# Four convolution and attention layers on eight cores: new order at image changes and in the tail

### What is the reference?

```python
x = x + _L0_conv_ref(_gn(x), L0_conv_W, L0_conv_b)            # grouped 3x3 convolution, channels and places traded
x = x + _L1_conv_ref(_gn(x), L1_conv_weight, L1_conv_bias)    # 1x1 convolution
x = x + _L2_conv_ref(_gn(x), L2_conv_w_qkv, L2_conv_w_lin, L2_conv_b_lin, 16)
x = x + _L3_conv_ref(_gn(x), L3_conv_w_qkv, L3_conv_w_lin, L3_conv_b_lin, 16)

def _L2_conv_ref(x, w_qkv, w_lin, b_lin, n_heads):            # _L3_conv_ref is the same
    ...
    q, k, v = jnp.split(qkv, 3, axis=-1)
    q = _rope(q)
    k = _rope(k)
    q = jax.nn.softmax(q, axis=-1) * scale
    k = jax.nn.softmax(k, axis=-2)
    context = jnp.einsum('bnhd,bnhe->bnde', k, v)
    o = jnp.einsum('bnhd,bnde->bnhe', q, context)
    ...

def _gn(v, G=32, eps=1e-05):                                  # mean and variance over a whole image
    g = v.reshape(B_, G, C_ // G, H_, W_)
    m = jnp.mean(g, axis=(2, 3, 4), keepdims=True)
    s = jnp.var(g, axis=(2, 3, 4), keepdims=True)
    return ((g - m) / jnp.sqrt(s + eps)).reshape(v.shape)
```

### What does the change do?

At an image change, GpSimd does divide_o(t) ahead of the power of the group norm (and not behind it); VectorE does rotate(t+1, KEY) ahead of gn_end and attention_input of the late tile, and rotate(t+1, Q) behind them; and q of tiles 8 and 12 goes to the bank SPARE, with a wait on a key rotation long done in place of the query rotation of the tile before. In the tail, context(15) comes ahead of linear(14); two keep-clock matmuls move from behind context(15) to where attend(15) had one, which has two now; VectorE spreads the second half of the last context (`spread_last`, semaphore `ctx_half`); and the last division of o is on VectorE and not on GpSimd.

```diff
--- before.py
+++ after.py
@@ -138,7 +138,7 @@
         OT = pairs[3]
 
         kv_pair = [pairs[2 if t.t == 2 else 0] for t in TILES]
-        q_bank = [banks[6] if t.t == 2 else QB for t in TILES]
+        q_bank = [banks[6] if t.t == 2 else SPARE if late_input(t) else QB for t in TILES]
         KV = [pair[:].rearrange("p (u w n) -> p u w n", u=U, w=2) for pair in kv_pair]
 
         xr_loaded = [[sem(f"xr_loaded{b}{q}") for q in range(PIECES)] for b in range(B)]
@@ -166,7 +166,7 @@
         sum_done, rsum_done, div_done = sem("sum_done"), sem("rsum_done"), sem("div_done")
         o_turned, o_rsum = sem("o_turned"), sem("o_rsum")
         kt_done, qt_done = sem("kt_done"), sem("qt_done")
-        ctx_sum, ctx_done, o_sum, o_done = sem("ctx_sum"), sem("ctx_done"), sem("o_sum"), sem("o_done")
+        ctx_half, ctx_sum, ctx_done, o_sum, o_done = sem("ctx_half"), sem("ctx_sum"), sem("ctx_done"), sem("o_sum"), sem("o_done")
         lin_done, w_done, out_done, last_out = sem("lin_done"), sem("w_done"), sem("out_done"), sem("last_out")
         last_x_done = sem("last_x_done")
         stored = [sem(f"stored{i}") for i in range(2)]
@@ -277,7 +277,10 @@
 
             def q(t):
                 pe.wait_ge(xn_dve, t.t + 1)
-                bank_free(t, rot_done[Q])
+                if late_input(t):
+                    pe.wait_ge(rot_done[KEY], t.t - 1)
+                else:
+                    bank_free(t, rot_done[Q])
                 for u in range(U):
                     for k in range(CH):
                         last = pe.matmul(q_bank[t.t][:, u * C:(u + 1) * C],
@@ -315,6 +318,8 @@
                     pe.wait_ge(rot_done[Q], 3)
                 pe.wait_ge(qt_done, t.t + 1)
                 pe.wait_ge(ctx_done, t.t + 1)
+                if t.t == LAST:
+                    pe.wait_ge(ctx_half, 1)
                 for s in range(S):
                     for tb in range(TB):
                         tok = tb * S + s
@@ -349,14 +354,10 @@
             pe.wait_ge(attn_loaded[Bs], 16 * 2)
             for t in TILES:
                 n2, p = t.t and tile(t.t + 2), tile(t.t - 1)
-                if t.t == LAST:
-                    linear(p)
                 context(t)
                 if t.t == 0:
                     keep_clock(2, banks[7])
-                if t.t == LAST:
-                    keep_clock(2)
-                elif p:
+                if p:
                     linear(p)
                 if t.t == LAST - 1:
                     keep_clock(2)
@@ -365,8 +366,10 @@
                 attend(t)
                 if t.t == 0:
                     keep_clock(3, CT)
-                elif t.t >= LAST - 1:
+                elif t.t == LAST - 1:
                     keep_clock(1)
+                elif t.t == LAST:
+                    keep_clock(2)
                 if n2:
                     kv(n2)
             linear(TILES[LAST])
@@ -440,7 +443,7 @@
                 if t.t:
                     act.wait_ge(o_sum, t.t)
                 act.wait_ge(ctx_sum, t.t + 1)
-                for cg in range(TB):
+                for cg in range(TB if t.t < LAST else TB // 2):
                     rows = slice(cg * SQ, (cg + 1) * SQ)
                     last = act.activation(C4[rows, cg, :, 0:D].rearrange("p a e b -> p a b e"),
                                           CT[rows, :].rearrange("p (s b e) -> p b s e", s=S, b=TB),
@@ -674,6 +677,17 @@
                     last = dve.transpose(QT[t.t % 2][:, :, u * HEADS:(u + 1) * HEADS, :].rearrange("p a h b -> p h a b"),
                                          QZ[t.t % 2][:, :, u:u + 2, :])
                 last.then_inc(qt_done, 1)
+
+            def spread_last():
+
+                t = TILES[LAST]
+                dve.wait_ge(o_sum, LAST)
+                dve.wait_ge(ctx_sum, LAST + 1)
+                for cg in range(TB // 2, TB):
+                    rows = slice(cg * SQ, (cg + 1) * SQ)
+                    last = dve.tensor_scalar(C4[rows, cg, :, 0:D].rearrange("p a e b -> p a b e"),
+                                             CT[rows, :].rearrange("p (s b e) -> p b s e", s=S, b=TB), SCALE, None, ALU.mult)
+                last.then_inc(ctx_half, 1)
 
             def transpose_o(t):
                 if t.t >= 2:
@@ -726,17 +740,19 @@
             peaks(second, Q)
             for t in TILES:
                 n1, n2, n3, pp = tile(t.t + 1), tile(t.t + 2), tile(t.t + 3), tile(t.t - 2)
-                if late_input(n2):
-                    gn_end(EV[A, n2.batch])
-                    attention_input(n2)
                 if n1:
                     if t.t > 1:
                         rotate(n1, KEY)
+                        if late_input(n2):
+                            gn_end(EV[A, n2.batch])
+                            attention_input(n2)
                         rotate(n1, Q)
                         transpose_v(n1)
                     if t.t:
                         peaks(n1, KEY)
                 transpose_q(t)
+                if t.t == LAST:
+                    spread_last()
                 if t.t == 0:
                     rotate(third, KEY)
                 if n1:
@@ -757,6 +773,11 @@
                     attention_input(n3)
 
             t = TILES[LAST]
+            i = LAST % 2
+            dve.wait_ge(lin_done, LAST - 1)
+            dve.wait_ge(o_rsum, LAST + 1)
+            dve.tensor_tensor(o_sb[i][:].rearrange("p e u h -> p e (u h)"), o_sums[i][:, 0:D],
+                              o_rtotal[:, i].unsqueeze(1).to_broadcast([P, D, U * HEADS]), ALU.mult).then_inc(o_done, 1)
             dve.wait_ge(lin_done, LAST + 1)
             dve.wait_ge(stored[LAST % 2], 16 * (B * TOK4 // 2 - 1))
             dve.wait_ge(last_x_done, 1)
@@ -865,9 +886,9 @@
                     if t.t:
                         each(sub, n1)
                     divide_k(n1)
+                    divide_o(t)
                     if ends(pp):
                         gn(EV[A, pp.batch])
-                divide_o(t)
             t = TILES[LAST]
             for m in range(CH):
                 last = pool.tensor_scalar(quads(last_x[:, m]), natural(X[:, t.batch, m, t.j * C:(t.j + 1) * C]),
```

### Where does the old version spend its time?

The page is one execution under the profiler, slowest core; times in us unless marked ns, Lnnn a source line. Parts: engine busy times, 40 slices in busy tenths (PEclk is TensorE's granted clock), DMA queues, the critical chain, the costliest instruction groups (busy, mean ns, idle before and its releaser), DMA issues.

```text
span 271.1 us, 7451 instructions; the slowest of 8 cores (268.4 to 271.1 us)
## 1 busy us (share of the span) xinstructions
PE 243.9 (90%) x3154; PEld 147.8 (55%) x3154; DVE 220.4 (81%) x456; ACT 141.9 (52%) x235; POOL 155.0 (57%) x146
## 2 busy tenths in 40 slices
PE   0889999999999999999997799999869999998764
PEld 0347544454555756657564556658445756655532
DVE  1693958999995599999997899999898899989311
ACT  1122030175036959568585549577456759759240
POOL 9101025143555467667665858676577778887424
PEclk9999999998888888888888688888876889999797
DMA  7944260040000000000000000000010100101102
GB/s 146 303 174 99 102 199 0 0 143 12 2 0 2 4 1 4 2 2 0 2 2 0 2 1 2 2 4 0 2 39 2 39 22 23 41 2 41 39 2 77
DMA packets 5248, 10.45 MB, mean 39 GB/s; under 512 B 736, under 2 KB 2784, under 8 KB 5216
## 3 DMA queue, kind: packets, MB, share of 16 engines
q1 hardware_dynamic: 5216, 9.98, 11.9%
HBM read 7.88 MB, written 2.10 MB: 37 GB/s over the span
## 4 chain that ended last, share of the span: by engine, by line
PE 48%; DVE 22%; POOL 10%; ACT 9%; issue 6%; DMA 3%; SPq 0%; ACTq 0%; DVEq 0%; POOLq 0%
PE pair L293 12%; PE pair L238 8%; PE pair L283 7%; PE pair L251 6%; ACT C L445 5%; POOL RA L812 5%; PE pair L336 4%; PE pair L307 4%; PE pair L258 4%; PE pair L323 4%; DVE TS L616 3%; DMA XR<-xr 3%; DVE KT L665 3%; DVE RA L636 2%; DVE total L650 2%
## 5 line engine op out<-in xcount | busy, mean ns | idle before, releaser
L293 PE MATMUL pair<-wq_sb,XN 128*128 128x512 f32 x128 | 69.1, 690 | 0.0
L445 ACT ACTIVATE C<-pair 32x512 f32<-32x512 f32 x64 | 42.4, 662 | 50.6 <-PE pair L307 50.0
L812 POOL TENSOR_TENSOR RA<-RA,RB 128x512 f32<-128x512 f32 x32 | 40.5, 1273 | 26.2 <-DVE RB L638 26.2
L336 PE MATMUL pair<-o_sb,wl_sb 128*128 128x256 f32 x128 | 38.1, 450 | 6.6 <-POOL o_sb L832 6.6
L435 ACT ACTIVATE V<-VT 32x512 f32<-32x512 f32 x64 | 40.4, 631 | 6.3 <-DVE VT L657 5.2
L293 PEld LDWEIGHTS pair<-wq_sb,XN 128*128 128x128 f32 x128 | 26.4, 215 | 30.7 <-issue 29.2
L817 POOL TENSOR_TENSOR RA<-RA,peak 128x512 f32<-128x512 f32 x32 | 34.0, 1063 | 10.0 <-DVE peak L646 10.0
L386 ACT ACTIVATE XN<-X,norm 128x256 f32<-128x256 f32 (+1 forms) x36 | 21.9, 662 | 27.8 <-DVE norm L510 27.8
L336 PEld LDWEIGHTS pair<-o_sb,wl_sb 128*128 128x128 f32 x128 | 26.6, 219 | 13.5 <-issue 5.6
L258 PE MATMUL pair<-ones 128*128 128x512 f32 x50 | 26.4, 669 | 8.0 <-DMA XR<-xr 8.0
L832 POOL TENSOR_TENSOR o_sb<-o_sums,o_rtotal 128x512 f32<-128x512 f32 x16 | 20.4, 1272 | 14.3 <-DVE o_rtotal L687 14.1
(11 more groups left out here) (66 smaller groups left out, 349.5 us busy)
## 6 DMA issues: line engine op xcount, KB each, us to landing
XR<-xr SPq DMA_DIRECT2D x8, 306.0 KB, 8.3
X<-x SPq DMA_DIRECT2D x4, 512.0 KB, 6.0
y<-lin_sb SPq DMA_DIRECT2D x7, 256.0 KB, 2.2
wq_sb<-wq SPq DMA_DIRECT2D x2, 768.0 KB, 5.0
w_sb<-w SPq DMA_DIRECT2D x1, 640.0 KB, 8.4
wl_sb<-wl SPq DMA_DIRECT2D x2, 256.0 KB, 5.3
w_sb<-w SPq DMA_DIRECT2D x1, 256.0 KB, 2.7
rope_sb<-rope SPq DMA_DIRECT2D x1, 256.0 KB, 5.2
```

Source lines behind the costliest of these rows:

```text
L293: last = pe.matmul(kv_pair[t.t][:, u * BANK:(u + 1) * BANK], XN[t.batch][:, k, t.j * C + u * P:t.j * C + (u + 1) * P], wq_sb[:, t.layer, k ...
L336: last = pe.matmul(W[:, m * C:(m + 1) * C], wl_sb[:, t.layer, u, m * P:(m + 1) * P], o_sb[t.t % 2][:, :, u, :], start=u == 0, stop=u == U - 1)
L445: last = act.activation(C4[rows, cg, :, 0:D].rearrange("p a e b -> p a b e"), CT[rows, :].rearrange("p (s b e) -> p b s e", s=S, b=TB), AC ...
L812: pool.tensor_tensor(ra, ra, RB[w][t.t % 2][:], ALU.add).then_inc(add_done[w], 1)
```

### How long did it take before?

| What | Value |
|---|---|
| Median of 3 runs | 270.12 us (269.63 to 270.89) |
| Profiled execution, span of core 1 | 272.94 us, 271.1 us |
| Spans of the 8 cores | 268.4 to 271.1 us |
| Busy: PE, DVE, POOL, ACT | 243.9, 220.4, 155.0, 141.9 us |
| Context(7) to context(8), 160.10:171.40 | PE busy 11.30 of 11.30 us, PEclk 0.81 |
| Image change 1, context(6) to context(7) | starts at 143.84 and 160.13 |
| - 150.80:154.20 (q of tile 8) | PEclk 0.56 |
| Image change 2, 194.10:210.50 | PE busy 12.82 of 16.40 us, PEclk 0.75 |
| Tail 252.40:256.80 (linear(14), context(15)) | PE busy 4.32 of 4.40 us, PEclk 0.67 |
| Tail 256.80:261.10 | PE busy 3.57 of 4.30 us, PEclk 0.95 |
| Tail 261.10:263.80 | PE busy 0.96 of 2.70 us, PEclk 1.00 |
| Tail 263.80:267.40 (the last linear) | PE busy 3.51 of 3.60 us, PEclk 0.54 |

### Did it help?

New time over old: 0.9717, so faster.

The kernel with the change took 263.06 us (median of 4 runs, 262.07 to 263.37) against 270.32 us (4 runs): a ratio of 0.9717, 95% interval 0.9685 to 0.9749. The profiled execution took 262.07 us.

A forecast was written before the change was run, and what follows sets the result against it. TensorE was taken to bound the steady stretch, so only the two image changes (3.7 us) and the tail (4.3 us) could pay: 270.1 - 3.7 - 4.3 = 262.1 us, range 260.0 to 264.4.

The forecast's parts named there:

- TensorE is back to back in the steady stretch.: Steady stretch: TensorE busy 11.30 of 11.30 us, so a change pays only at the two image changes and in the tail.
- Image changes: attend 1.5 to 2.2 us earlier, twice, 3.7 us.: Both image changes: key rotation fills VectorE's wait, q starts earlier, attend starts 1.5 to 2.2 us earlier; 3.7 us together.
- The other bank frees q from the query rotation, divide_o goes ahead of the power.: Image changes: with the key rotation in the wait, these let q start near 148.6 instead of 150.87.
- Attend of the last tile 2.75 us earlier.: Tail: context first, linear under a spread shared by two engines; attend starts near 256.9 instead of 259.68, 2.75 us gained.
- The division: 0.65 us.: Tail: last division takes 1.26 us on GpSimd, about 0.7 on VectorE with one handover less; 0.65 us gained.
- nothing else on the end path grows; last_x moves earlier: Tail: nothing else on the end path grows and last_x moves earlier on GpSimd; no term in the sum.
- The last linear, 0.9 us from the clock.: Tail: last linear took 3.51 us at clock 0.54 against 2.4 usual; keep-clock pairs fill a shorter gap, 0.9 us likely.
- The strongest way to the other side, kv at half clock.: Image changes: clock lowered during kv instead of q, doubling its 4.5 us twice (+9.0), last linear slow; 272.0 us; slower 0.02.

### Why was the prediction right in its sum, and where its steps missed?

The forecast was 262.1 us (260.0 to 264.4), faster; the kernel took 263.06 us against 270.32. That the sum came within 1 us is partly luck: too much for the image changes and too little for the tail. **The main cause of the gain is the tail: with the tail part alone the ratio was 0.9820 (4.9 us), with the image part alone 0.9929 (1.9 us; 2.8 us on top of the tail part).** In the tail the gain has two parts of similar size: attend, which needs the context matmuls and their spread, starts about 2.9 us earlier, since the context matmuls now come ahead of the linear of tile 14 and two engines share the spread; and the last division leaves GpSimd, which is worth 2.4 us.

- *"TensorE is back to back in the steady stretch."* True of the profiled execution only. There TensorE filled a tile's 11.30 us at a granted clock of 0.81. In the kernel after, at 1.00, the same tile takes 11.4 us, TensorE busy 10.01 of 11.40 and VectorE 11.23: VectorE sets it. The kernel before had mean clocks of 0.97 to 0.99 in 11 other executions and took 269.88 to 271.64 us in them, so the base did not hang on that clock, and the gains above are measured against those executions. The Trainium skill, page "TensorE: Matmul & The Clock Gate", section Part 1: The HAM clock gate, tells of a peak-current limiter that takes a whole die to 13/16 (0.8125) of the clock when three of its cores run dense matmuls. The trace agrees on the level, 0.81, and in the profiled execution before it stood on all eight cores. It differs in when this comes: the same matmuls on all eight cores had 1.00 in their steady tiles in the profiled execution of the kernel after, and with the image part alone cores 0 and 1 stood at 0.81 (202 to 213 us) while cores 2 and 3 of their die had 1.00. The measurement decides here.
- *Image changes: attend 1.5 to 2.2 us earlier, twice, 3.7 us.* The mechanism held: the key rotation fills the 1.14 us in which VectorE waited for GpSimd's power, and the query transpose on VectorE then ends the wait (TensorE idles 1.72 us for it). Attend starts 8.95 us after the context matmuls of its tile and not 10.2 to 11.5, and between the same contexts before and behind both changes a core gained 3.1 to 4.1 us. The step that missed is the one from a core's gain to the metric, which is the slowest of eight cores: the image part alone brought 1.9 us there, though the median core gained 2.7. In its profiled execution the slowest core gained as much as the others in both changes, but had begun its first attention tile 2.8 to 3.8 us after them. That some cores ran at a mean clock of 0.91 to 0.92 in 4 of its 8 executions explains little: these took 269.04 us in the mean, the others 268.65.
- *"The other bank frees q from the query rotation, divide_o goes ahead of the power."* Half right. With both undone and the moved rotation kept, the second image change still took 13.95 to 13.99 us, but the first took 14.8 to 16.3 and not 13.9. About 1 us of that is normalizing on VectorE, which takes 2.45 and not 1.47 us there, beside a residual on GpSimd that the division has pushed back; the rest, on seven of eight cores, is a q at a lowered clock (2.72 to 3.75 against 1.99 us). That kernel took 264.24 us, with an interval that overlaps that of the whole change.
- *Attend of the last tile 2.75 us earlier.* Right in size: from the first matmul of the tail it starts at 3.0 us where the linear of tile 14 runs at full clock (1.99 us) and at 4.4 to 4.7 us where it does not (2.7 to 3.5 us), against 6.0 and 7.2 to 7.6 us in the kernel before. The forecast took 2.42 us for this linear; seven of eight cores of the profiled execution after had 2.7 to 3.5 us. Not all of the gain is the order: with ScalarE alone spreading, cores with a fast linear start at 4.06 and not 3.02 us.
- *The division: 0.65 us.* The division and its handover measured 0.6 to 0.65 us. The sum lacked what hung on it: *"nothing else on the end path grows; last_x moves earlier"* was noted and priced at nothing. GpSimd works in order. Blocked in the division, it did last_x (2.30 us) and the residual of tile 14 (1.65 us) only afterwards, and the last stores are issued behind tile 14's. With the division back on GpSimd, ahead of these two, the last stores were issued 12.97 us after context(15); with it on GpSimd, but behind those two, 11.21 us; with it on VectorE 10.56 us. The queue's order is 1.76 us.
- *The last linear, 0.9 us from the clock.* Wrong. Its 3.51 us stood in one core's trace; the other seven cores of that execution had 1.96 or 1.97 us, as the kernel after has. And fast or slow it was off the path: the core with 3.51 us issued its last stores 13.21 us after the last context, one with 1.97 us at 13.17, because both waited for GpSimd. The 2.4 us that it was compared with were no full-clock time either (1.97 us is). The 0.9 us that were not there stood in for part of the 1.76 us that were left out. In the new tail the final addition does wait for the last linear, so a slow one would cost time now; on the 48 cores profiled with the moved keep-clock matmuls, whose result nobody reads, it took 1.96 or 1.97 us, and on 3 of the 16 with the old ones about 3.5. No run moved them alone.
- *The strongest way to the other side, kv at half clock.* It came on one core of eight, and small: there kv of tile 8 took 4.74 us and the first image change 15.59, and from context(6) to context(14) that core took 94.5 us against 93.8 to 93.9 on the others. On the others kv took 3.70 us, as it did in the kernel with the tail part alone; the 4.5 us of the forecast were kv at the 0.81 of the profiled execution before.

What stays open: what sets off a pair of cores at a lowered mean clock. It is not bound to the change: the kernel before had a pair at 0.87 to 0.88 in 2 of 7 later executions on another chip (277.4 and 277.5 us). Open too is why the linear of tile 14 runs at full clock on some cores and not on others, which is worth 1.6 us at the end.

### What carries over to other kernels?

Before a tail is summed along the matmul engine, walk back from the last store on every in-order queue: work that depends on nothing late (here last_x and a residual) must not stand behind an instruction that waits for the last result. Read the profiled core against the other cores and the profiled time against the median before pricing anything by its clock: a slow matmul that one core of eight shows is no term of a sum until something waits for its end. And a gain that each core shows can shrink in a metric that takes the slowest of eight.

### What did the runs show of the hardware that was not expected?

- The granted clock was 0.81 through most of the attention part in one execution (means of 0.867 to 0.878 on the cores; 0.971 to 0.986 in 11 others of the same program), at a cost of only 2.6 us of 270 (272.94 against a median of 270.3), since in most tiles of the first attention layer VectorE takes 11.4 us where TensorE at 0.81 takes 11.3. In the second layer 0.81 costs 0.7 us per tile (11.3 against 10.6).
- Idle TensorE time of like length did not always lower the clock. With the moved rotation alone, 2.3 and 1.6 us of idling around a linear led to a q at 0.50 in the first image change, 2.3 and 1.3 us to a q at 1.00 in the second, in the same execution and on the same core. In the whole change, 2.18 us of idling behind a linear at 1.00 led to a q of 3.67 us at 0.54 on core 1, 2.15 us to one of 1.99 us at 1.00 on core 4.
- VectorE's normalizing is two instructions. With the moved rotation alone they took 1.06 and 1.45 us in the first image change, 2.45 together, each beside a GpSimd instruction. In the whole change they took 1.05 us beside GpSimd's addition and 0.49 us with GpSimd idle, 1.47 together, and the same with the tail part alone, where the first ran beside the residual. Each of the long ones ended 0.23 or 0.24 us after the GpSimd instruction beside it. The Trainium skill, page "SBUF — State Buffer", section SBUF: two separate sides, says that VectorE, in some of its modes, and GpSimd share a port pair as an exclusive lock, held for the whole instruction. The trace agrees: the long ones look like a wait for GpSimd's end.
